# Output projection of an attention stage in three products of rounded parts, with a shared staging tile and side work placed anew

## What was changed

Weights and attention results of the output projection are split into a rounded fp32r part and the rest: the weights once (p_hi, p_lo, in unit 2 of the first image), the attention results per tile of 128 tokens by a new piece of side work, "lift": ScalarE copies with rounding, VectorE subtracts. The last image writes these parts into xT_hi and xT_lo, which are free by then; all others share a_hi and a_lo, one tile deep. TensorE makes nine matmuls instead of three per tile. wproj moves into the space of attnT that is free at the start. The position parts' staging tile wst becomes the keys' tile kst, with the waits that this needs. All lists of side work have new entries.

```diff
-place("aggregate", 1, 0, [5])
-place("transpose", 1, 0, [17, 17, 19, 21, 21, 22, 22, 23, 23, 24])
-place("project", 0, 1, [0, 0, 1, 2, 2, 3, 4, 5, 5, 6, 6, 6, 7, 7, 8])
-place("project", 0, 2, [8, 9, 9, 11, 12, 12, 14, 15, 16, 18, 18, 20, 20, 20, 20])
-place("project", 1, 0, [25, 25, 26, 26, 26, 27, 28, 28, 28, 28, 29, 30, 30, 32, 32])
-place("out", -1, 0, [10, 13, 18, 19, 24, 29, 29, 31])
-place("spread", 1, 0, [0, 0, 1, 1, 1, 1, 4, 4, 4, 4])
-place("normalise", 1, 0, [8, 8, 8, 9, 9, 9, 9, 9, 9, 10])
-INVERSE_AT = 6
+place("aggregate", 1, 0, [3])
+place("transpose", 1, 0, [17, 17, 19, 22, 22, 22, 23, 23, 24, 24])
+place("project", 0, 1, [0, 1, 2, 2, 3, 4, 4, 5, 6, 6, 6, 6, 7, 7, 8])
+place("project", 0, 2, [8, 9, 9, 10, 11, 12, 13, 14, 16, 18, 18, 20, 20, 21, 21])
+place("project", 1, 0, [25, 25, 26, 26, 27, 28, 28, 28, 28, 29, 29, 30, 31, 32, 32])
+place("lift", -1, 0, [11, 13, 14, 18, 27, 28, 29, 30])
+place("out", -1, 0, [12, 14, 15, 19, 28, 29, 30, 31])
+place("spread", 1, 0, [1, 1, 1, 1, 1, 1, 1, 2, 2, 2])
+place("normalise", 1, 0, [7, 9, 9, 9, 9, 9, 9, 10, 10, 13])
+INVERSE_AT = 4
...
-        qst, kst, wst = (sb(n, [P, TOK]) for n in ("qst", "kst", "wst"))
-        vst = qst
+        qst, kst = (sb(n, [P, TOK]) for n in ("qst", "kst"))
+        vst, wst = qst, kst
...
+        def lifted(i, t):
+            if i < B - 1:
+                return a_hi[:, :, :], a_lo[:, :, :]
+            cols = slice(t * P, (t + 1) * P)
+            return xT_hi[:, :, cols], xT_lo[:, :, cols]
...
+            def lift(i, t):                                     # ScalarE
+                act.wait_ge(attn_ready, (i + 1) * NU)
+                if i * NT + t and i < B - 1:
+                    act.wait_ge(out_done, i * NT + t)
+                nc.scalar.activation(lifted(i, t)[0], attnT[:, i % 2, :, t * P:(t + 1) * P], ACT.Identity).then_inc(a_hi_ready, 1)
...
                 if kind == "k":
                     if group:
-                        act.wait_ge(k_placed, group * N_KEYS_PLACED)
+                        act.wait_ge(w_placed, group * N_PLACED)
...
+                if j * PAIR + q == 2:
+                    act.wait_ge(late_loaded, N_LATE)
+                    nc.scalar.activation(p_hi[:, :, :], wproj, ACT.Identity).then_inc(p_hi_ready, 1)
...
                     if h == 0:                                  # VectorE, position parts
                         dve.wait_ge(rows_ready, (group + 1) * 2)
-                        if group:
-                            dve.wait_ge(w_placed, group * N_PLACED)
+                        dve.wait_ge(k_placed, (group + 1) * N_KEYS_PLACED)
...
+            def lift(i, t):                                     # VectorE
+                dve.wait_ge(a_hi_ready, i * NT + t + 1)
+                high, low = lifted(i, t)
+                nc.vector.tensor_tensor(low, attnT[:, i % 2, :, t * P:(t + 1) * P], high.bitcast(F32), ALU.subtract)\
+                    .then_inc(a_lo_ready, 1)
...
+                if j * PAIR + q == 2:
+                    dve.wait_ge(p_hi_ready, 1)
+                    nc.vector.tensor_tensor(p_lo[:, :, :], wproj, p_hi[:, :, :].bitcast(F32), ALU.subtract).then_inc(p_lo_ready, 1)
...
             attended(B // 2 - 1, PAIR - 1)
+            for t in range(4):
+                lift(B - 1, t)
             for t in range(NT):
+                if t + 4 < NT:
+                    lift(B - 1, t + 4)
                 projected(B - 1, t, t % 4)
...
             def out(i, parity, t, bank):                        # TensorE
-                pe.wait_ge(attn_ready, (i + 1) * NU)
-                for c in range(CC):
-                    last = nc.tensor.matmul(ps[:, bank, 0:D], attnT[:, parity, c, t * P:(t + 1) * P], wproj[:, c, :],
-                                            start=(c == 0), stop=(c == CC - 1))
+                pe.wait_ge(a_lo_ready, i * NT + t + 1)
+                if i == 0 and t == 0:
+                    pe.wait_ge(p_lo_ready, 1)
+                high, low = lifted(i, t)
+                for n, (held, moving) in enumerate(((high, p_hi), (low, p_hi), (high, p_lo))):
+                    for c in range(CC):
+                        last = nc.tensor.matmul(ps[:, bank, 0:D], held[:, c, :], moving[:, c, :], start=(n == 0 and c == 0),
+                                                stop=(n == 2 and c == CC - 1))
                 last.then_inc(out_done, 1)
```

More of the change, by code:

```diff
@@ L216, in attention_block @@
         w_hi, w_lo = rounded("w_hi", [P, CC, 3 * D]), rounded("w_lo", [P, CC, 3 * D])
-        wproj = sb("wproj", [P, CC, D])
         qkb = sb("qkb", [P, 2 * NG])
@@ L223, in attention_block @@
         ident = sb("ident", [P, P])
+        p_hi, p_lo = rounded("p_hi", [P, CC, D]), rounded("p_lo", [P, CC, D])
+        a_hi, a_lo = rounded("a_hi", [P, CC, P]), rounded("a_lo", [P, CC, P])
         xT_hi, xT_lo = rounded("xT_hi", [P, CC, TOK]), rounded("xT_lo", [P, CC, TOK])
@@ L252, in attention_block @@
         xhT_done, xT_hi_ready, xT_lo_ready = sem("lnT"), sem("xnh"), sem("xnl")
+        p_hi_ready, p_lo_ready, a_hi_ready, a_lo_ready = (sem(n) for n in ("ph", "pl", "ah", "al"))
         w_hi_ready, w_lo_ready, through_weights, bias_ready, bias_raw = (sem(n) for n in ("wh", "wl", "thr", "bias", "biasr"))
@@ L266, in attention_block @@
         wqkv = attnT.rearrange("p a c t -> p (a c t)")[:, 0:CC * 3 * D].rearrange("p (c n) -> p c n", c=CC)
+        wproj = attnT.rearrange("p a c t -> p (a c t)")[:, 4 * 3 * D:4 * 3 * D + CC * D].rearrange("p (c n) -> p c n", c=CC)
         N_SMALL = 16 * 5
@@ L337, in _ @@
             sp.dma_start(projb[:, :], w["proj_b"].partition_broadcast(P)).then_inc(late_loaded, 16)
-            sp.dma_start(wproj[:, :, :], w["proj_w"].rearrange("(k p) n -> p k n", p=P)).then_inc(late_loaded, 16)
+            sp.dma_start(wproj, w["proj_w"].rearrange("(k p) n -> p k n", p=P)).then_inc(late_loaded, 16)
             def load_rows(i, h):
@@ L546, in body @@
                         normalised(image, parity, k, task_bank(q, n))
+                    elif kind == "lift":
+                        lift(image, k)
             slots(act, body)
+            for t in range(NT):
+                lift(B - 1, t)
         @block.vector
@@ L602, in out_of_projection @@
                     if group:
-                        dve.wait_ge(k_placed, group * N_KEYS_PLACED)
+                        dve.wait_ge(w_placed, group * N_PLACED)
                     nc.vector.tensor_scalar(kst[:, HALF:TOK], ps[:, bank, :], SCALE, kb[:, g:g + 1],
```

## What the kernel has to compute

```python
xn = _layer_norm(x, norm1_w, norm1_b)
win = ...                                   # windows of 14 x 14, 12 heads of 32
q, k, v = split(win @ qkv_w + qkv_b)
attn = einsum('bqc,bkc->bqk', q * scale, k) + rel_h + rel_w
out = einsum('bqk,bkc->bqc', softmax(attn), v)
out = out @ proj_w + proj_b                 # the output projection, 384 x 384
x = shortcut + out
xn2 = _layer_norm(x, norm2_w, norm2_b)
x = x + (gelu(xn2 @ fc1_w + fc1_b) @ fc2_w + fc2_b)
# then a spectral mix: Hartley transform, block MLP on the kept modes, inverse, plus x
```

## The kernel as it stood

| what | value |
|---|---|
| median of 3 runs | 2744.92 us (2739.07 to 2750.75) |
| the profiled execution | 2742.77 us, span 2741.0 us, granted clock 0.97 |
| TensorE matmul busy over the span | 2573.0 us, 94% |
| VectorE, ScalarE, GpSimd busy | 1301.6 us (47%), 1182.1 us (43%), 686.8 us (25%) |
| stretch 490 to 620 us (130 us): TensorE, VectorE, ScalarE, GpSimd busy | 129.38, 80.88, 67.51, 48.31 us |
| stretch 750 to 880 us (130 us): the same | 125.60, 80.22, 63.88, 49.52 us |
| output projection matmuls (L765) | 384 passes, busy 141.3 us, from 271.7 to 1307.4 us |
| fp32r subtraction in the MLP (L1216), 128 x 512 | 691 ns each |

### Profiler output for the unedited kernel

The page is one execution under the profiler, slowest core; times in us unless marked ns, Lnnn a source line. Parts: engine busy times, 40 slices in busy tenths (PEclk is TensorE's granted clock), DMA queues, the critical chain, the costliest instruction groups (busy, mean ns, idle before and its releaser), DMA issues. The chain is left out here.

```text
span 2741.0 us, 59894 instructions
## 1 busy us (share of the span) xinstructions
PE 2573.0 (94%) x23426; PEld 2021.6 (74%) x23426; DVE 1301.6 (47%) x2839; ACT 1182.1 (43%) x3575; POOL 686.8 (25%) x668
## 2 busy tenths in 40 slices
PE   5999999999999999998699999999999969999996
PEld 5767677776767677775588888889888957767763
DVE  5656656565766656555433333333333233333335
ACT  2545455554554445553433443343344314444440
POOL 0334333433433333333111111111111111111110
PEclk9989999999999999999899999999999979999998
DMA  6111222212222221211311111111111046553338
GB/s 161 47 48 43 66 63 58 76 38 74 56 71 64 69 59 49 61 41 56 122 44 58 35 37 46 55 34 37 46 55 35 29 126 155 145 137 101 79 86 301
DMA packets 133862, 202.96 MB, mean 74 GB/s; under 512 B 39140, under 2 KB 118372, under 8 KB 132308
## 3 DMA queue, kind: packets, MB, share of 16 engines
q1 hardware_dynamic: 111624, 169.60, 22.8%
q10 hardware_dynamic: 22032, 30.47, 3.1%
HBM read 98.55 MB, written 63.70 MB: 59 GB/s over the span
## 5 line engine op out<-in xcount | busy, mean ns | idle before, releaser
L473 ACT ACTIVATE prob<-ps,nmax 98x196 f32<-98x196 f32 (+2 forms) x1056 | 433.2, 421 | 527.9 <-DVE nmax L556 527.9
L442 POOL TENSOR_TENSOR prob<-prob,rinv 98x784 f32<-98x784 f32 (+2 forms) x264 | 394.3, 1493 | 786.0 <-DVE rinv L562 785.7
L556 DVE TENSOR_REDUCE nmax<-ps 98x4 f32<-98x784 f32 (+2 forms) x264 | 254.3, 964 | 160.5 <-PE ps L823 155.4
L823 PE MATMUL ps<-kaug,qaug 64*98 64x196 f32 (+2 forms) x2496 | 246.7, 350 | 43.9 <-DVE attnT L593 26.8
L1137 ACT ACTIVATE p_hid<-psp,p_fc1b 128x512 f32<-128x512 f32 x192 | 132.4, 690 | 343.6 <-PE psp L1248 230.2
L1246 PE MATMUL psp<-p_w_hi,p_hid_hi 128*128 128x384 f32 x768 | 266.5, 347 | 0.0
L1247 PE MATMUL psp<-p_w_lo,p_hid_hi 128*128 128x384 f32 x768 | 258.9, 337 | 0.0
L1248 PE MATMUL psp<-p_w_hi,p_hid_lo 128*128 128x384 f32 x768 | 258.8, 337 | 0.0
L1216 DVE TENSOR_TENSOR p_hid_lo<-p_hid,p_hid_hi 128x512 fp32r<-128x512 f32 x192 | 132.7, 691 | 234.3 <-ACT p_hid_hi L1141 234.2
L823 PEld LDWEIGHTS ps<-kaug,qaug 64*98 64x98 f32 (+2 forms) x2496 | 150.7, 150 | 122.1 <-issue 98.1
L1246 PE MATMUL psp<-p_xn_hi,p_w_hi 128*128 128x512 f32 x576 | 231.9, 403 | 6.6 <-DVE p_xn_lo L1177 6.6
(11 more groups left out here) (156 smaller groups left out, 4836.3 us busy)
## 6 DMA issues: line engine op xcount, KB each, us to landing
ztm<-z SPq DMA_DIRECT2D x68, 192.0 KB, 3.6
y<-yo ACTq DMA_DIRECT2D x17, 768.0 KB, 3.4
xr<-in_x SPq DMA_DIRECT2D x16, 768.0 KB, 4.8
qaug<-qst SPq DMA_DIRECT2D x96, 128.0 KB, 2.4
qaug<-wst SPq DMA_DIRECT2D x96, 128.0 KB, 2.3
x<-xr SPq DMA_DIRECT2D x16, 768.0 KB, 3.6
p_xt<-x SPq DMA_DIRECT2D x64, 192.0 KB, 3.0
x<-p_xt SPq DMA_DIRECT2D x64, 192.0 KB, 2.3
```

The costliest lines, as they stand in the source:

```text
L442: nc.gpsimd.tensor_tensor(pr, pr, rinv[0:nq, q % 3, :].unsqueeze(2).to_broadcast([nq, GH, KEYS]), ALU.mult).then_inc(prob_ready, 1)
L473: last = nc.scalar.activation(prob[0:nq, q % 3, head, :], ps[0:nq, 2 * (q % 2) + head % 2, (head // 2) * KEYS:(head // 2 + 1) * KEYS], ACT ...
L556: nc.vector.tensor_reduce(nmax[0:nq, q % 3, :].rearrange("p (a b) -> p a b", b=2), src, AX.X, ALU.max, negate=True).then_inc(max_ready, 1)
L823: last = nc.tensor.matmul(ps[SECOND * s:SECOND * s + tokens(n), 2 * (q % 2) + head % 2, (head // 2) * KEYS:(head // 2 + 1) * KEYS], qaug[h ...
```

## Timing with the edit

About level: a run takes 0.44% more time than it did.

The kernel became slower: 2756.8 us (2742.28 to 2769.29), with 2745.4 us for the kernel before in the same comparison; ratio 1.0044, 95% interval 1.0027 to 1.0061. Forecast were 2729 us and a range up to 2745 us. The profiled execution took 2768.88 us at a granted clock of 0.956 (before: 2742.77 us at 0.970), so it is the third longest of the 21 timed ones: its profile shows more of the loss than the median does.

The account below looks back on a forecast made before the run. TensorE, 96 to 99% busy in attention, was taken to set the pace. Output tiles -24 us, lifts +3, weight split +2, shared staging tile +3 gave -16 us, near 2729 us, range 2712 to 2745 us.

Parts of the forecast that it names:

- An output tile would push the next work back by 1.8 us instead of 2.14 us: Output projection on TensorE: nine fp32r products replace six fp32 passes, saving 0.37 us a tile, 24 us over 64 tiles.
- 3 us for the lifts: Per-tile ScalarE copy and VectorE subtraction, some 35 us per engine, mostly in slack, were taken to cost 3 us.
- 2 us for the weights: Splitting the projection weights once was taken to cost 2 us.
- The new placing moves nothing large: Side-work lists in attention: no large effect, as TensorE has only 3% of idle time to win back.
- Sharing the staging tile would cost 3 us, in the first group: Position sums wait until the keys are placed; 3 us was taken for the unoverlapped first group.
- just fits: In the steady flow, the position sums' wait for the keys' 12 transfers, landing about 1.9 us after issue, was to fit.
- The strongest way to a slower end: VectorE stalls for keys in 24 groups and for subtractions, starving scores and transposes: 55 us cost, about 2776 us; slower: 0.11.

## Review

### Why the prediction was wrong

The forecast was 2729 us, 16 us faster, with 2712 to 2745 us as the range; measured were 2756.8 us, 11.4 us slower, still within half a per cent, to which it had given a chance of 0.37.

**The main cause: TensorE spent more time at its low clock.** In the attention stage of the profiled execution the granted clock was at 0.5, which is 1.2 GHz, for 164 us after the change and 79 us before. Over the timed runs the mean was 210 us in the whole kernel (twice one less the granted clock, times the span), with 159 us in 25 runs of the kernel before. The runs of the changed kernel give the price: their times, from 2742 to 2769 us, follow the low time with a slope of 0.37 us for each us and leave a scatter of 1.7 us. The 25 runs of the kernel before have a slope of 0.30 to 0.31. So 50 us more cost an estimated 15 to 19 us, more than the whole 11.4 us. What is left without this term is no large gain: 8 us by the slope of the changed kernel, nothing by that of the kernel before.

That it is the clock and not waiting is shown best with the new lists alone, in the kernel before. Its attention stage ran the same 15838 matmuls. The stage took 17.6 us longer, of which 15.1 us were more busy time and 2.5 us more idle time of TensorE, with 123 us at the low clock instead of 79 us: 0.34 us for each us. That the low clock can be undone is shown by the run with 56 us of useless matmuls ahead of the transposes. It took 2755.4 us, no more than the change with 2756.8 us, with only 41 us of low clock in attention instead of 164 us (133 instead of 210 us in the whole, over the timed runs), and five middle images in a row at the full clock. By the slope of 0.37 the clock gave back 28 us of the 56; the useless work also filled 17 us in which TensorE had stood idle. It did not make the kernel faster than before.

**Where the low stretches come from.** In part from the new lists of side work. With them alone, without split and shared tile, the kernel took 2753.9 us with 2743.5 us beside it (ratio 1.0038, 1.0017 to 1.0059), and its mean low time was 183 us instead of 159 us. With the shared tile as well it was 198 us, with the split too 210 us. The lists put three transposes of the next image behind one unit, where the third stands 2.4 us for its bank in seven images, 16.8 us in all; in four middle images of the changed kernel the clock fell within 0.6 us of the end of that gap. They also leave units 20 to 27 without an output tile. In the last image, which has no transposes, this shows by itself: the clock was low for 27 us, from 1277.6 us to 1304.9 us, and rose just behind the first output tile, which had started at 1300.95 us. The kernel before had a tile behind unit 24; its low stretch lasted 6.8 us and ended as that tile started, at 1263.2 us. The Trainium skill, "TensorE: Matmul & The Clock Gate", section "What's actually happening", says that "the default state is throttled, and activity releases the throttle"; by that sentence added array work should bring the clock back, and the run with the useless matmuls agrees (41 us low instead of 164 us). How much of the fall is due to the gap and how much to the missing tile stays open: taking back the transposes' list moved the gap (17.4 us elsewhere, 2755.1 us), and moving one tile back to unit 24 cost 2780.4 us through other waits.

**Step by step.**
- An output tile would push the next work back by 1.8 us instead of 2.14 us, 24 us over 64 tiles (0.37 us a tile; the two figures themselves differ by 0.34 us, 22 us in all). Right in size: 1.77 us was measured at the full clock, 0.37 us less. But this is a saving of matmul time. Less 3 us for the lifts and 2 us for the weights it was to leave 19 us. Taking the split out of the changed kernel gave 2762.8 us, so the split is worth 8 us by the medians and 12 us by the ratios (1.0089 without it, 1.0044 with it). Of the missing part the clock explains about 4 us: without the split the low time was 198 us, with it 210 us. TensorE also stood idle 4 us more in the profiled attention (62.0 against 57.8 us).
- "The new placing moves nothing large". This is the step that failed. It cost 10.4 us by itself, of which 7 to 9 us are the 24 us more of low clock, by the two slopes. The prediction looked for idle time to win back and priced none of the lists for idle time that they make or for the clock. The profile before had the warning: its middle images took 152.9 us at clock 1.00 and 157.8 us at 0.96, alternately.
- Sharing the staging tile would cost 3 us, in the first group. Too little. The first group did cost that (the first scores wait 7.2 us instead of 3.9 us), but with the new lists kept, sharing adds 9 us by the medians (2762.8 us against 2753.9 us without it) and 14 us by the ratios. The prediction judged that the wait for the keys "just fits" from one group. It read the position products there as ending at 256.3 us, where the view ended; they ran for 3.72 us from 254.81 us, and VectorE's first sum started at 256.82 us, 0.2 us after the last transfer's estimated landing. In another place of the old lists it did not fit: sharing alone took 2769.7 us, 27 us more, because VectorE stood 85 us for the keys. The new lists, with the position parts one unit later, bring that to 16.2 us.
- The strongest way to a slower end, VectorE standing for the keys in every group, named the right wait for the shared tile, but with the old lists it came once per image with about 10 us, and in this change it was not the main cost.

The three parts add up: 10.4 us for the lists, 9 us for sharing, less 8 us for the split, are 11 us by the medians, as measured. For the profiled executions, in attention, it is 27 us: the first row maxima came 5 us later, TensorE stood idle 14 us more (62.0 against 48.1 us) and was busy 9 us more (1203.9 against 1195.2 us). As the output tiles save 24 us of busy time, the low clock took an estimated 32 us of it, for 85 us more of low clock. That is 0.38 us for each, near the slope of 0.37.

### What to carry to other kernels

Before pricing a change to side work on a TensorE that looks 97% busy, read the granted clock for each repeating stretch and not only the mean. Two like stretches that differ by the clock mark a place where a change of order can cost more than the waits that it makes. Count the tasks behind one unit against the banks that they share. Heavy matmuls in a thin stretch kept the clock up here when they were added as filler; moving a real output tile back there cost 24 us through other waits, so that remedy has to be tried and not assumed. A buffer that is shared to make room is priced on every place of the schedule where its two uses come close, not on one.

### What the runs showed of the hardware

- Added matmuls can be free: 56 us of fp32r work of 384 columns left the time at 2755.4 us (2756.8 us without it) and cut the low clock in attention from 164 to 41 us.
- The same work at the same place need not have the same clock. In the kernel before, a stretch of 14 us just ahead had 11.82 us of matmuls in one image and 11.60 us in the next; behind the first the clock fell to 0.51, behind the second it stayed at 1.00. What decides between them was not found.
- At the low clock the eight score matmuls took 1.63 us instead of 0.91 us, but a us at the low level cost only 0.30 to 0.37 us over whole runs of the two kernels. That waits and other engines fill a part is the likely reason, not shown.
- Three fp32r products of 384 columns (nine matmuls, 1.77 us to the next work) were quicker than one fp32 product of the same shape (six passes, 2.14 us).
